# Five loop rounds instead of four in a one-core mixture-of-experts kernel, with the third batch's choice two steps later

## What was changed

`FIRST` gets one more entry, so the loop has rounds of 8, 8, 8, 16 and 31 tiles instead of 8, 16, 16 and 31. Round 1 needs only the first four tiles of tokens of the second batch (8 dispatches), round 2 the other four (8 dispatches). For that the second batch's rank gets a tenth block, the total of its first half, and `place_slots(1)` copies it. Rounds 3 and 4 are those of the third and fourth batch. There are five tables instead of four, each table's numbers and rows in two successive places. In VectorE's order table 1 moves before the loop and into step 0; the third batch's choice moves from before the loop and step 0 to steps 1 and 2, its rank to step 3, its placement from step 1 to step 3, table 2 to steps 3 and 4, table 3 (the third batch's) to steps 5 and 6; choice, rank, placement and table of the fourth batch each move one step later. TensorE's wait for the third batch's placement in step 2 goes.

```diff
-FIRST = (0, 8, 24, 40, 72)
+FIRST = (0, 8, 16, 24, 40, 72)
+ROUNDS = len(FIRST) - 1
...
+        def round_for(batch, t):
+            return batch if batch == 0 or batch == 1 and t < B_TILES // 2 else batch + 1
...
             def first_of_round(r):
                 sp.wait_ge(S["q_tables"], r + 1)
-                sp.wait_ge(S[f"d_out{r}"], 16 * 2 * B_TILES)
-                if r == BATCHES - 1:
+                sp.wait_ge(S[f"d_out{r}"], 16 * (B_TILES if r in (1, 2) else 2 * B_TILES))
+                if r == ROUNDS - 1:
...
                                             XR[:, 2 * b + t // 4, t % 4, :], None)\
+                        .then_inc(S[f"d_out{round_for(b, t)}"], 16)
...
+                blocks = B_TILES + 1 + (batch == 1)
+                out = rank_at(batch, blocks)
...
                 for t in range(B_TILES):
-                    pe.matmul(out[:, t:, :], ones[:, :], counts[:, t, :].unsqueeze(1).to_broadcast([P, B_TILES + 1 - t, E]),
+                    upto = blocks if t < B_TILES // 2 else B_TILES + 1
+                    pe.matmul(out[:, t:upto, :], ones[:, :], counts[:, t, :].unsqueeze(1).to_broadcast([P, upto - t, E]),
...
-                if p == 1:
-                    rank(2)
                 if p == 2:
                     pe.wait_ge(S["w2_in"], 16)
-                    pe.wait_ge(S["q_place"], 3)
...
-                    if p == 8:
+                    if p == 3:
+                        rank(2)
+                    if p == 9:
                         rank(3)
...
-                then(dve.tensor_copy(q_total[batch], ranks[:, n, :]))
+                if batch == 1:
+                    then(dve.tensor_copy(q_total[1], ranks[:, n + 1, :]))
+                then(dve.tensor_copy(q_total[round_for(batch, n)], ranks[:, n, :]))
...
-            dve.wait_ge(S["b_logit"], PAIRS - 2)
-            choose_place(2, 0)
+            table_numbers(1)
             for p in range(STEPS + 2):
...
-                if p == 8:
-                    place_slots(3)
+                if p in (3, 9):
+                    place_slots((2, 3)[p // 9])
...
                 if p == 0:
+                    table_rows(1)
+                if p == 1:
+                    dve.wait_ge(S["b_logit"], PAIRS - 2)
+                    choose_place(2, 0)
+                if p == 2:
                     choose_place(2, 1)
                     choose_count(2)
-                    table_numbers(1)
-                if p == 1:
-                    table_rows(1)
-                    place(2)
+                if p == 3:
+                    place_rest(2)
+                    table_numbers(2)
                 if p == 4:
-                    table_numbers(2)
+                    table_rows(2)
                 if p == 5:
-                    table_rows(2)
+                    table_numbers(3)
                 if p == 6:
+                    table_rows(3)
+                if p == 7:
                     dve.wait_ge(S["b_logit"], PAIRS + 2)
                     choose_place(3, 0)
-                if p == 7:
+                if p == 8:
                     choose_place(3, 1)
                     choose_count(3)
...
-                if p == 8:
-                    place_rest(3)
                 if p == 9:
-                    table_numbers(3)
+                    place_rest(3)
                 if p == 10:
-                    table_rows(3)
+                    table_numbers(4)
+                if p == 11:
+                    table_rows(4)
```

More of the change, by code:

```diff
@@ L316, in metaformer @@
         ql2 = area(rsum_far, 0)
-        q_total_all = ql2(BATCHES * E)
-        q_total = [q_total_all[:, b * E:(b + 1) * E] for b in range(BATCHES)]
+        q_total_all = ql2(ROUNDS * E)
+        q_total = [q_total_all[:, r * E:(r + 1) * E] for r in range(ROUNDS)]
         q_used, q_have, q_wordf = ql2(3 * E), ql2(E), ql2(32 // BUFS)
@@ L355, in metaformer @@
             "b_gate b_logit q_iota q_token q_tri q_dve q_ready q_exp_done q_count q_rank q_mixed q_place "
-            "q_tables d_out0 d_out1 d_out2 d_out3 pad_far pad_in f_pe f_act f_dve f_h f_silu f_hid f_ht "
+            "q_tables d_out0 d_out1 d_out2 d_out3 d_out4 pad_far pad_in f_pe f_act f_dve f_h f_silu f_hid f_ht "
             "rs_zero k_zero w_zero r_cat c_weighed c_weighed_b c_sum c_done out_sent").split()}
@@ L374, in round_of @@
         def round_of(j):
-            return max(r for r in range(BATCHES) if FIRST[r] <= j)
+            return max(r for r in range(ROUNDS) if FIRST[r] <= j)
+        def round_for(batch, t):
+            return batch if batch == 0 or batch == 1 and t < B_TILES // 2 else batch + 1
         def rank_at(batch, n):
@@ L489, in pads @@
             def pads():
-                sp.wait_ge(S["q_tables"], BATCHES)
+                sp.wait_ge(S["q_tables"], ROUNDS)
                 for e in range(E):
@@ L641, in dispatch @@
                     pool.indirect_dma_start(xs_dram, bass.IndirectOffsetOnAxis(ap=idx_dispatch[:, b, k, t:t + 1], axis=0),
-                                            XR[:, 2 * b + t // 4, t % 4, :], None).then_inc(S[f"d_out{b}"], 16)
+                                            XR[:, 2 * b + t // 4, t % 4, :], None)\
+                        .then_inc(S[f"d_out{round_for(b, t)}"], 16)
             places = ((b, t, k) for b in range(BATCHES) for t in range(B_TILES) for k in range(2))
@@ L1039, in rank @@
                 pe.wait_ge(S["q_count"], batch + 1)
-                out = rank_at(batch, B_TILES + 1)
+                blocks = B_TILES + 1 + (batch == 1)
+                out = rank_at(batch, blocks)
                 counts = q_cnt[:, batch * B_TILES:(batch + 1) * B_TILES, :]
                 if batch > 0:
-                    pe.matmul(out, ones[:, :], q_run[:, batch, :].unsqueeze(1).to_broadcast([P, B_TILES + 1, E]),
+                    pe.matmul(out, ones[:, :], q_run[:, batch, :].unsqueeze(1).to_broadcast([P, blocks, E]),
                               start=True, stop=False)
                 for t in range(B_TILES):
-                    pe.matmul(out[:, t:, :], ones[:, :], counts[:, t, :].unsqueeze(1).to_broadcast([P, B_TILES + 1 - t, E]),
+                    upto = blocks if t < B_TILES // 2 else B_TILES + 1
+                    pe.matmul(out[:, t:upto, :], ones[:, :], counts[:, t, :].unsqueeze(1).to_broadcast([P, upto - t, E]),
                               start=(batch == 0 and t == 0), stop=False)
@@ L1370, in place_slots @@
                 dve.wait_ge(S["q_rank"], batch + 1)
-                ranks = rank_at(batch, n + 1)
-                then(dve.tensor_copy(q_total[batch], ranks[:, n, :]))
+                ranks = rank_at(batch, n + 2)
+                if batch == 1:
+                    then(dve.tensor_copy(q_total[1], ranks[:, n + 1, :]))
+                then(dve.tensor_copy(q_total[round_for(batch, n)], ranks[:, n, :]))
                 then(dve.tensor_tensor(by_tile(q_slot, n), ranks[:, 0:n, :], over_tiles(q_first, n), ALU.add))
@@ L1394, in table_numbers @@
                 n = FIRST[r + 1] - FIRST[r]
-                whole = r == BATCHES - 1
+                whole = r == ROUNDS - 1
                 parts = 2 * E if whole else E
@@ L1433, in table_rows @@
                 n = FIRST[r + 1] - FIRST[r]
-                parts = 2 * E if r == BATCHES - 1 else E
+                parts = 2 * E if r == ROUNDS - 1 else E
                 past = by_part(q_jcmp, n, parts)
@@ L1441, in table_rows @@
                 dve.wait_ge(S["q_tables"], r + 1)
-                if r + 1 < BATCHES:
+                if r + 1 < ROUNDS:
                     then(dve.tensor_tensor(q_end[:, 0:E], q_end[:, 0:E], q_new[:, 0:E], ALU.subtract))
@@ L1563, in _ @@
                     dve.tensor_tensor(q_diff, q_m[1], q_m[0], ALU.subtract).then_inc(S["q_ready"], 1)
-                if p == 8:
+                if p == 9:
                     place_rest(3)
-                if p == 9:
-                    table_numbers(3)
                 if p == 10:
-                    table_rows(3)
+                    table_numbers(4)
+                if p == 11:
+                    table_rows(4)
                 if p == 13:
```

## The computation

```
t = layernorm(tokens)                     # 4096 x 128
logits = t @ gate_w.T                     # 8 experts
weights, indices = top_k(logits, 2); weights = softmax(weights)
for e in range(8):
    h = silu(t @ w1[e].T) * (t @ w3[e].T) # 384 wide
    out += combine[:, e] * (h @ w2[e].T)
```

## Baseline

| | before |
|---|---|
| median of 3 runs | 391.15 us (389.53 to 391.28) |
| the profiled execution's own time | 390.03 us |
| its span | 388.0 us, mean granted TensorE clock 0.945 |
| TensorE matmul busy | 327.7 us (84%) |
| VectorE busy | 228.3 us (59%) |
| GpSimd busy | 219.9 us (57%) |
| ScalarE busy | 170.7 us (44%) |
| dispatches, L641 | 64, 62.5 us busy |
| scatters, L670 | 71, 69.4 us busy |

### Its profile

One profiled execution on the slowest core, in us unless ns is written; L12 is line 12 of the kernel. 1 busy time (PEld: TensorE's weight loads), 2 busy tenths in 40 slices (PEclk: granted clock), 3 DMA queues, 4 the chain that ended last, 5 costly groups with the idle time before them and its releaser, 6 DMA issues.

```text
span 388.0 us, 7237 instructions
## 1 busy us (share of the span) xinstructions
PE 327.7 (84%) x2135; PEld 273.7 (71%) x2135; DVE 228.3 (59%) x700; ACT 170.7 (44%) x346; POOL 219.9 (57%) x257
## 2 busy tenths in 40 slices
PE   1899999995289999889685599979999999999930
PEld 0566665622158888768574599979999999999920
DVE  2376555346264479897967148785555455546844
ACT  1355544422212443328342244435645444546833
POOL 3375344030386863888877770077777777644550
PEclk9999999999589999989989699989999999999985
DMA  7990000003622324705221421123433222228535
GB/s 213 308 237 15 3 0 0 0 3 88 134 54 57 83 60 175 254 29 190 58 76 56 112 77 42 29 76 87 122 90 90 83 84 82 77 62 273 184 107 189
DMA packets 26073, 38.37 MB, mean 99 GB/s; under 512 B 5508, under 2 KB 16280, under 8 KB 25512
## 3 DMA queue, kind: packets, MB, share of 16 engines
q1 hardware_dynamic: 20408, 28.64, 26.2%
q0 software_dynamic: 4320, 8.92, 6.9%
q10 hardware_dynamic: 1312, 0.40, 0.7%
HBM read 22.16 MB, written 12.60 MB: 90 GB/s over the span
## 4 chain that ended last, share of the span: by engine, by line
PE 70%; DVE 9%; POOL 7%; DMA 6%; issue 4%; SPq 1%; ACT 1%; ACTq 0%; POOLq 0%; DVEq 0%
PE psum L1110 18%; PE psum L1094 11%; PE psum L899 8%; POOL xs_dram L641 6%; PE psum L1087 5%; PE psum L992 4%; PE psum L880 4%; PE psum L888 3%; PE psum L965 3%; PE psum L1004 2%; DMA rwc<-in_rwc 2%; PE psum L1079 2%; PE psum L911 1%; PE psum L936 1%; PE psum L986 1%
## 5 line engine op out<-in xcount | busy, mean ns | idle before, releaser
L670 POOL DMA_INDIRECT y_dram<-spec,idx_scatter x71 | 69.4, 978 | 35.1 <-issue 17.4
L641 POOL DMA_INDIRECT xs_dram<-images,idx_dispatch x64 | 62.5, 976 | 36.9 <-DVE idx_dispatch L1382 18.5
L1110 PE MATMUL psum<-RS,xgt_hl 128*128 x142 | 52.7, 371 | 6.6 <-DVE shared L1500 5.6
L817 ACT ACTIVATE shared<-psum 128x384 f32<-128x384 f32 x71 | 34.4, 489 | 46.1 <-PE psum L1110 45.9
L1500 DVE TENSOR_TENSOR shared<-shared,psum 128x384 f32<-128x384 f32 x71 | 38.3, 552 | 26.0 <-ACT shared L817 25.8
L1110 PE MATMUL psum<-w_hi,xgt_hl 128*128 x142 | 49.4, 348 | 0.0
L1506 DVE COPY spec<-psum 128x256 f32<-128x256 f32 (+1 forms) x36 | 15.1, 420 | 41.4 <-PE psum L1079 28.3
L1110 PE MATMUL psum<-w_lo,xgt_hl 128*128 x142 | 38.2, 351 | 0.0
L568 POOL TENSOR_TENSOR buf<-star 128x512 f32<-128x512 f32 (+1 forms) x8 | 10.1, 1267 | 44.9 <-DVE star L1174 44.9
L1110 PEld LDWEIGHTS psum<-RS,xgt_hl 128*128 128x128 f32 x142 | 28.1, 198 | 8.1 <-issue 8.1
L965 PE MATMUL psum<-RS,coef 128*128 128x512 f32 x48 | 20.9, 511 | 14.6 <-DMA RS<-r_dram 11.4
(11 more groups left out here) (195 smaller groups left out, 647.8 us busy)
## 6 DMA issues: line engine op xcount, KB each, us to landing
shared<-xs_dram SPq DMA_DIRECT2D x71, 65.0 KB, 1.8
star<-in_w SPq DMA_DIRECT2D x2, 1536.0 KB, 8.9
rw<-spec SPq DMA_DIRECT2D x8, 256.0 KB, 3.8
turned_b<-spec SPq DMA_DIRECT2D x8, 256.0 KB, 4.2
images<-y_dram SPq DMA_DIRECT2D x8, 256.0 KB, 4.3
out<-T SPq DMA_DIRECT2D x8, 256.0 KB, 2.0
spec<-in_w SPq DMA_DIRECT2D x1, 1536.0 KB, 6.5
shared<-in_sp_even SPq DMA_DIRECT2D x1, 1280.0 KB, 14.2
```

The costliest lines, as they stand in the source:

```text
L641: pool.indirect_dma_start(xs_dram, bass.IndirectOffsetOnAxis(ap=idx_dispatch[:, b, k, t:t + 1], axis=0), XR[:, 2 * b + t // 4, t % 4, :], ...
L670: pool.indirect_dma_start(y_dram, bass.IndirectOffsetOnAxis(ap=idx_scatter[:, j:j + 1], axis=0), yo[:, b * P:b * P + P], None).then_inc(S[ ...
L817: act.activation(silu[j % 2], p_h1[j % 2][:, 0:HID], ACT.Silu).then_inc(S["f_silu"], 1)
L1110: mm = pe.matmul(h[:, 0:HID], xgt[j // 2 % 2][xs][:, j % 2 * P:j % 2 * P + P], w_hl[ws][:, cols], start=(n == 0), stop=(n == 2))
```

## Forecast, written ahead of the run

TensorE was taken to be delayed some 11 us in steps 1 to 3, by VectorE's gate product, late dispatches for tiles 8 and 9, and the lower clock. Step-by-step starts summed to -9.3 from 390.6: 381.3, range 378.0 to 385.5.

## Measured

Change in run time: -2.4%.

The changed kernel takes 381.92 us (median of 4 runs, 381.06 to 382.48), the kernel before 391.21 (389.53 to 391.89, 4 runs). The ratio is 0.9757, 95% interval 0.9725 to 0.979: 9.3 us faster. The forecast was 381.3, range 378.0 to 385.5.

What follows compares the result with a forecast made beforehand.

Steps and rivals of the forecast that it cites:

- The start of the loop, +0.2: Before the loop: one more copy in the second batch's slots delays VectorE, which the first step waits for, by 0.2 us.
- Step 1's stand goes, TensorE itself is next: Step 1: the 3.5 us stand for the gate product goes; step 2 starts at 204.1, a gain of 2.7.
- Tile 9 at 208.1, cover 0.6: Step 2: tile 9 is in 5.9 us after the 8th dispatch, at 208.1; TensorE wants it at 208.7.
- Step 3 at full clock: Step 3 takes 4.98 us instead of 6.59, plus 0.4 for the third batch's rank; step 4 starts at 214.5.
- The stands before steps 5 and 7: TensorE waits for gate products behind VectorE's placement and table work: 1.3 us before step 5, 0.6 before step 7.
- Steps 7 to 12 as before: Steps 7 to 12 hold the same sum as now, so step 13 and the end come 9.3 us earlier.
- rival B: No clock fall after the last table's stand (1.3), smaller stands before steps 5 and 7 (up to 1.2): 378.8; chance 0.10.
- GpSimd's slack of 1.4: GpSimd's queue before tile 54's scatter: 5.6 us of slack, 4.2 used up, 1.4 left, costed at nothing.
- Rival C: GpSimd's queue: past 1.4 us of lateness each microsecond goes straight to the end; likelier 383.3 to 386.3; chance 0.05.
- signs of being wrong: Tile 9 later than 209, the fourth batch's first dispatch after 248, or a clock under 0.9 in steps 5 to 8.
- A: VectorE becomes the bound of steps 1 to 6 and two steps at the lower clock cost 2.9: 384.2; chance 0.20.
- D: Tile 8 is held by something else, leaving under 3 us of gain: 387.6 to 390.6; chance 0.03.

Runs made afterwards that it cites:

- second profile: The changed kernel run again unedited, against the kernel before: 381.34 us, ratio 0.9752.
- third profile: The changed kernel run a third time unedited, against the kernel before: 381.25 us, ratio 0.9781.
- one-input kernel: The changed kernel with VectorE's 12 two-input low-part operations (L1311) replaced by one-input reductions, results not those of the reference: 381.65 us, ratio 0.9779.
- the last table cut: The changed kernel with the last table's numbers cut in two, in steps 10 and 11, its rows in step 12: 379.12 us, ratio 0.9726.
- the even order: The changed kernel with the last table and also tables 2 and 3 cut the same way: 378.75 us, ratio 0.972.
- the early dispatches: The even order with the last three of round 1's 8 dispatches issued before the last pair's scale: 377.37 us, ratio 0.9663; again 377.39, 0.966.

## Review

### Why the prediction was right

By its steps, forecast starts against those of the first and second profile of the changed kernel:

| step | forecast | first | second |
|---|---|---|---|
| 0 | 196.3 | 197.64 | 197.75 |
| 2 | 204.1 | 205.76 | 206.07 |
| 3 | 209.1 | 211.99 | 211.08 |
| 4 | 214.5 | 217.26 | 216.36 |
| 5 | 220.8 | 223.24 | 222.34 |
| 7 | 230.6 | 233.14 | 232.16 |
| 13 | 261.1 | 263.84 | 262.89 |

- **The start of the loop, +0.2: mis-sized.** It was +1.6, +1.7 and, in the third profile, +2.2. Three things make that up. First, spread: the last residual addition on VectorE (L1289) that comes before anything the change touches stands at 171.25, 172.91 and 171.87, and at 171.86 in the kernel before, so -0.6, +1.0 and 0.0. Second, the added copy: the operation L1387 behind it took 1.43, 1.41 and 1.43 instead of 0.39, until a sum of GpSimd's (L631) ended, and the stretch from this residual to the next grew from 11.27 to 11.95, +0.7. It is 11.94 to 11.96 in all eleven profiles of kernels with the copy and the two-input operations, but 10.70 with the same copy in the one-input kernel and 10.74 without it in the kernel with only the order moved. So the copy of 0.2 cost 0.7 here, and that it need not is shown by the one-input kernel; that the line-up of the two engines decides it is argued, not shown. Third, the hold: from the residual before the loop to the loop it is 3.7 in the kernel before and the second profile, and 5.2 in the first and third, where the dispatch of 3.47 and 3.48 delayed tiles 0 and 1, +1.5.
- **Step 1's stand goes, TensorE itself is next: right.** Forecast 3.6 long, measured 4.19 and 4.04; a stand of 0.4 for the gate product was left in the first, and in the second the step began at the lower clock (0.88 on average).
- **Tile 9 at 208.1, cover 0.6: right as a mechanism, and the cover was too small.** It was 5.9 behind the 8th dispatch by the forecast and 6.2 in the trace; the dispatch itself came 3.3 late, of which 1.2 was paid in step 2. The kernel with only the split shows that this was where 6.8 of the gain came from. The contention that the prediction weighed, 0.2 for each of the table's copies, did not show: in the first profile the dispatches at 198.38 and 199.64, beside a table's copies, took 0.96 each. GpSimd was held by another kind of operation and some 12 us earlier, beside the twelve low parts with two inputs; the prediction had no term for that.
- **Step 3 at full clock: right**, 5.27 and 5.28 against 5.4 with the rank.
- **The stands before steps 5 and 7: right, the first a little too dear.** Step 4 was 5.98 against 6.3, and step 6 5.14 and 5.03 against 5.0. In step 4 the extra cost as if it had begun 1.3 behind the step's start, not 1.59: the row of before has a wait of 0.18 for ScalarE (L807) in front of L1486, and in the changed kernel the placement's first part stands in front of that wait and covers it.
- **Steps 7 to 12 as before: right**, 30.7 in the first and second profile against the forecast's 30.5; in the third the clock did not fall and it was 29.1, the first half of rival B.
- **GpSimd's slack of 1.4: right in the first two profiles.** Idle time in front of tile 54's scatter was 1.85 and 1.77, of which 0.30 is there always: 1.55 and 1.47. In the third, where TensorE kept its clock, it was 0.31, so the slack was gone, and step 32 still took 4.34. Rival C's price of one for one was wrong both ways: loads that start 2.2 to 2.3 later behind step 31 than in the changed kernel cost 1.2 to 1.6 (the last table cut, and the even order without and with the early dispatches), and 3.3 later cost 4.4.
- **The end, and luck in the number.** Steps 0 to 12 gained 8.1, 9.2 and 10.0 in the three profiles, where the forecast has 9.5; the start lost 1.6 to 2.2, where it has 0.2; and the time from step 35 on was 0.3 to 0.7 shorter, where it has nothing. So the profiled executions gained 7.55, 8.46 and 8.43, and not 9.3. The medians did gain 9.3, as the profiled execution of before was a quick one (390.03 against a median of 391.21). The mechanism is borne out; that the forecast's gain is that of the medians is partly luck.
- **Two of the prediction's own signs of being wrong came.** Tile 9 was in later than 209 (211.6 and 212.0 in the first and third profile), and the fourth batch's first dispatch came after 248 (249.31, 248.40 and 249.64). Both are absolute times that moved with the late start, and TensorE was late as well. The first cost the 1.0 to 1.2 of step 2; the second cost nothing that the profiles show.

Rivals: A's two stands came without a fall of the clock; in none of the three profiles was the clock below 1.00 in steps 2 to 10. B came in part in one. C is real: the kernel with the fourth batch one step later shows it whole, those with the cut tables in part. D is refuted by the kernel with only the split.

### What to carry to other kernels

Two delays in a row on one chain, each ended by another engine: taking away the first alone moved nothing (ratio 1.001), taking away the second alone brought 6.8, both 9.55 on the same chip. So a null result for one edit says nothing of its worth behind another. And when the bounding engine is made faster, look at once for the queue whose head did not move with it: here GpSimd's 87 issues of 1.26 behind one placement had some 1.5 us of room; TensorE's gain beyond it was taken back in part (1.6 of 4.2 with the last table cut), and a later head cost more than its lateness, 90 us behind it. A long chain of small dependent operations in a loop is free up to the engine's slack in each step and paid in full beyond; cutting three tables at that mark (with three dispatches drawn forward) was worth 4 us more.

### What the runs showed that I had not expected

- Indirect dispatches on GpSimd (0.96 us) were held to 3.47 and 3.48 us beside VectorE's two-input operations in two of thirteen profiles, to 1.35 or so in the other eleven, and not at all beside one-input operations of the same length in the one profile of these. In the two, back-to-back operations on VectorE (0.6 each) held them over several of these operations, not over one.
- In the other direction VectorE's small operations waited for GpSimd's sums of 128 x 512: 1.43 for one of 0.29 to 0.39.
- The stand of 2.5 us for the last table was followed by a step at a granted clock of 0.71 to 0.74 in seven of the eight profiles that have it, and of 1.00 in one, the third of the changed kernel. Stands of 0.3 to 1.0 in steps 1 to 6 of the changed kernel never were.
- The loop's step 0 ran at 0.50 to 0.55 in the three profiles of the changed kernel and at 0.69 in the kernel before, behind TensorE's waits in front of the loop.
